# Narrow cross-attention layers: another order of the steps of a visit on three engines

### What does this kernel compute?

```python
def _L2_xattn_ref(x, y, Wq, bq, Wk, bk, Wv, bv, Wo, bo):
    D_EMBED, D_CROSS, D_ATT, N_HEADS = (256, 192, 256, 16)
    ...
    q = _split_heads(x @ Wq + bq)
    k = _split_heads(y @ Wk + bk)
    v = _split_heads(y @ Wv + bv)
    scale = 1.0 / math.sqrt(D_HEAD)
    scores = jnp.einsum('bhqd,bhkd->bhqk', q, k) * scale
    weights = jax.nn.softmax(scores, axis=-1)
    out = jnp.einsum('bhqk,bhkd->bhqd', weights, v)
    ...
    return out @ Wo + bo
```

### Which lines change?

On TensorE a visit's order was scores, weighted values, (shift), values, first maxima, keys, second maxima; it becomes first maxima, scores, second maxima, keys, weighted values, (shift), values. ScalarE and VectorE are put in a matching order, and values are projected 10 visits ahead where they were 9.

```diff
@@ maxima_uses
+                yield from [(c, k, "m0"), (c, k, "m1")] * exists(c, k, 8)
                 yield from [(c, k, "shift")] * (k == 6 and -1 <= c < BATCH - 1)
-                yield from [(c, k, "m0"), (c, k, "m1")] * exists(c, k, 8)
@@ TensorE
                 project_keys(0, -2, 5, 9)
+                project_values(0, -2, 5, 9)
 
                 def body(i, c, v):
+                    max_part(i, c, v, 8, 0)
                     if c >= 0:
                         scores(i, c, v)
-                        if c or v:
-                            pool_values(i, c, v, 1)
+                    max_part(i, c, v, 8, 1)
+                    project_keys(i, c, v, 10)
+                    if c >= 0 and (c or v):
+                        pool_values(i, c, v, 1)
                     if v == 6 and -1 <= c < BATCH - 1:
                         shift_rows(i, c, v)
-                    project_values(i, c, v, 9)
-                    max_part(i, c, v, 8, 0)
-                    project_keys(i, c, v, 10)
-                    max_part(i, c, v, 8, 1)
+                    project_values(i, c, v, 10)
@@ ScalarE
                 keys_out(0, -2, 5, 9)
+                values_out(0, -2, 5, 9)
@@ ScalarE, a visit, after the exponentials
-                    values_out(i, c, v, 9)
+                    keys_out(i, c, v, 10)
                     split_context(i, c, v, 11)
-                    keys_out(i, c, v, 10)
+                    values_out(i, c, v, 10)
@@ VectorE
                 def body(i, c, v):
+                    max_part(i, c, v, 8, 0)
+                    max_part(i, c, v, 8, 1)
+                    split_context(i, c, v, 11)
                     if v == 0 and c >= 1:
                         take_pooled(i, c - 1)
                     if v == 6 and -1 <= c < BATCH - 1:
                         shift_out(i, c, v)
                     if c >= 0:
                         add_tiles(i, c, v)
-                    max_part(i, c, v, 8, 0)
-                    split_context(i, c, v, 11)
-                    max_part(i, c, v, 8, 1)
```

### Where does the old version spend its time?

One profiled execution on the slowest core, in us unless ns is written; L12 is line 12 of the kernel. 1 busy time (PEld: TensorE's weight loads), 2 busy tenths in 40 slices (PEclk: granted clock), 3 DMA queues, 4 the chain that ended last, 5 costly groups with the idle time before them and its releaser, 6 DMA issues. The chain is left out here.

```text
span 5217.2 us, 105214 instructions
## 1 busy us (share of the span) xinstructions
PE 4335.3 (83%) x41600; PEld 3396.4 (65%) x41676; DVE 3160.3 (61%) x5361; ACT 2315.9 (44%) x4075; POOL 1096.7 (21%) x813
## 2 busy tenths in 40 slices
PE   6999999999986337999977999998697999994167
PEld 4676767676753225888845788886485888884055
DVE  4777777777735664444343667765465667666833
ACT  2454545454523112444332666664334666662033
POOL 1334344444314420000030011100321011100022
PEclk9999999999987667999988999999798999997578
DMA  2111111111100003433100111110011111112075
GB/s 65 39 44 39 45 38 46 38 45 39 47 19 16 4 12 93 112 111 110 45 28 26 42 39 38 38 40 19 11 45 41 38 39 39 38 38 97 2 285 173
DMA packets 223148, 276.87 MB, mean 53 GB/s; under 512 B 34148, under 2 KB 192619, under 8 KB 221804
## 3 DMA queue, kind: packets, MB, share of 16 engines
q1 hardware_dynamic: 215820, 251.65, 16.3%
q0 software_dynamic: 6880, 18.85, 1.7%
HBM read 250.86 MB, written 29.88 MB: 54 GB/s over the span
## 5 line engine op out<-in xcount | busy, mean ns | idle before, releaser
L534 POOL TENSOR_TENSOR b_e_sum<-b_e_sum,b_e 128x1024 f32<-128x1024 f32 (+1 forms) x176 | 422.4, 2400 | 738.6 <-ACT b_e L740 738.6
L1247 DVE TENSOR_REDUCE b_max_parts<-b_maxima 128x4 f32<-128x1024 f32 (+1 forms) x448 | 497.7, 1111 | 112.0 <-PE b_maxima L1089 101.8
L839 DVE TENSOR_TENSOR b_eL<-b_e,b_eH 128x1024 fp32r<-128x1024 f32 (+1 forms) x208 | 446.0, 2144 | 120.5 <-ACT b_eH L743 119.1
L1216 ACT ACTIVATE b_e<-b_scores 128x1024 f32<-128x1024 f32 (+1 forms) x416 | 405.1, 1021 | 149.5 <-PE b_scores L1110 149.5
L740 ACT ACTIVATE b_e<-b_pair 128x1024 f32<-128x1024 f32 (+1 forms) x208 | 212.9, 1024 | 434.0 <-PE b_pair L603 434.0
L1259 DVE TENSOR_TENSOR b_e_of_both<-b_e 128x1024 f32<-128x1024 f32 x192 | 235.2, 1225 | 279.9 <-ACT b_e L1216 279.9
L792 DVE TENSOR_REDUCE b_max_parts<-b_pair 128x1 f32<-128x1024 f32 (+1 forms) x256 | 252.1, 987 | 209.9 <-PE b_pair L577 209.9
L603 PE MATMUL b_pair<-b_qH,b_kHX 128*128 128x512 f32 (+1 forms) x832 | 346.2, 416 | 5.0 <-DVE b_qS L807 2.6
L1062 PE MATMUL b_kv<-b_cX,b_w_hi 128*128 128x256 f32 (+1 forms) x896 | 260.4, 302 | 94.5 <-ACT b_values L1202 72.2
L1106 PE MATMUL b_scores<-b_q_of_pair,b_keys 32*128 32x128 f32 x6656 | 315.2, 301 | 8.8 <-ACT b_e L1216 7.5
L180 PE MATMUL b_proj<-w_out,feat_T 128*128 128x256 f32 (+1 forms) x528 | 144.2, 421 | 189.3 <-PEq L87 189.3
(11 more groups left out here) (542 smaller groups left out, 11724.1 us busy)
## 6 DMA issues: line engine op xcount, KB each, us to landing
b_raw<-in_ctx_tiles_dram SPq DMA_DIRECT2D x192, 256.0 KB, 2.8
b_raw<-in_ctx_tiles_dram SPq DMA_DIRECT2D x208, 224.0 KB, 2.5
b_w<-in_l_experts_dram SPq DMA_DIRECT2D x64, 384.0 KB, 10.8
b_ctx_for_stats<-in_ctok_dram SPq DMA_DIRECT2D x96, 193.0 KB, 2.5
b_ctx_tok<-in_ctok_dram SPq DMA_DIRECT2D x96, 192.0 KB, 2.7
b_xT<-in_ctxT_dram SPq DMA_DIRECT2D x48, 256.0 KB
slots_x<-zero_rows SPq DMA_DIRECT2D x94, 128.0 KB, 1.8
b_x_in<-slots_x SPq DMA_DIRECT2D x94, 128.0 KB, 2.9
```

What stands on the lines that cost most here:

```text
L534: nc.gpsimd.tensor_tensor(es[0:KT[n], u, :], es[0:KT[n], u, :], e[0:KT[n], s, :], ALU.add).then_inc(es_added, 1)
L839: nc.vector.tensor_tensor(eL[r, s, :], e[r, s, :], eH[r, s, :].bitcast(F32), ALU.subtract).then_inc(eL_ready, 1)
L1216: nc.scalar.activation(e[0:n, s, o, :].rearrange("p (c r n) -> p r c n", c=KD, r=PAIRS), Q[0:n, :, o, :, :], ACT.Exp).then_inc(exp_done, 1)
L1247: nc.vector.tensor_reduce(mx[:, half * 4:half * 4 + 4, (v + ahead) % VISITS], M[:, :, :].rearrange("p x (y n) -> p (x y) n", y=2)[:, :, 0: ...
```

### What were the times without the change?

| what | value |
|---|---|
| time, median of 3 | 5219.63 us (5219.52 to 5234.64) |
| the profiled execution: own time, span | 5219.0 us, 5217.2 us |
| busy over the span: PE, DVE, ACT, POOL | 83%, 61%, 44%, 21% |
| scores of the two narrow layers run | from 2887.7 us; last one at 4748.3 us |
| stretch 3100 to 3200 us: PE, DVE, ACT busy, granted clock | 94.65, 69.72, 62.35 us of 100; 1.00 |
| stretch 3700 to 3800 us: PE busy, granted clock | 71.79 us of 100; 0.78 |
| stretch 2700 to 2800 us: PE busy, granted clock | 78.47 us of 100; 0.86 |
| from a batch's `q_of_pair` to the next one's | 3135.74 to 3183.12 us |
| VectorE, once a batch: reciprocal (L1301), take_pooled (L1278, two), pairs (L1282, two) | 0.95; 0.42 each; 0.43 and 0.42 us |
| VectorE, first split of a short tile (L1238, 128x128) | 1.15 us |

### What happened to the run time?

Change in run time: +4.4%.

The changed kernel takes 5458.12 us (5455.11 to 5463.78), beside 5227.14 us for the kernel before: a ratio of 1.0442, 95% interval 1.0418 to 1.0467, so 231 us slower.

A forecast was written before the change was run, and what follows sets the result against it. A loop through the single maxima buffer was to bound the narrow layers: seven 7.4 us turns, 52.0 us, with once-a-batch work and short-tile corrections 54.5 us per batch; 7.1 us more times 32 gives 5447 us. Predicted 5440 us, 5330 to 5530.

The forecast's parts named there:

- What the change was to win: TensorE's waits in both narrow layers, mostly before the key projection: about 2.8 us per batch, 89 us over 32 batches.
- Size of a turn: One turn of the loop through the single maxima buffer: 7.4 us, where TensorE's own work is 6.6; seven make 52.0 us.
- The clock: Aside that more idle TensorE could lower its clock (0.80 to 0.86 in stretches busy 71 to 78%), lengthening the batch further.
- Number of batches: Both narrow layers taken as 32 batches, each 7.1 us longer: 227 us.
- The other side: VectorE's splits find their copies earlier, reduction hides behind scores, waits vanish: 5131 us; chance of faster 0.08.

### Why was the prediction right?

**Main cause.** The new order is slower because it closes a loop over three engines through the single maxima buffer: second maxima, key projection (TensorE), key evacuation, context copy (ScalarE), split, addition, reduction of the next first maxima (VectorE), next second maxima. From the first to the last scores the two layers lost 188 of the 231 us, and TensorE waited 106.9 us for those reductions in one layer, where it had waited 7.5. With ScalarE's copy alone moved to the head of the visit the kernel took 5207 us, 0.997 of the kernel before; with VectorE's addition alone put ahead of its split 5292 us, 1.014; with both 5242 us, 1.0015. Moving the copy opens the loop; moving the addition takes its 1.2 us out of a turn of 7.2 us, which is then shorter than the 6.6 us that a visit took before. The two savings don't add, so neither engine's order is the cause by itself.

**What the change was to win.** The prediction said that TensorE's wait before the key projection, until ScalarE has emptied the buffer of the values, would vanish: it did, from 72.2 us in both layers to 1.5. It put all waits between visits at 89 us at most; the loop gave back more than that.

**Size of a turn.** The loop was added up from rows of the kernel before, 7.4 us for an ordinary visit and 54.5 us for a batch. A batch is 54.7 us, and that close agreement is luck, two errors that cancel:

- *The turns: 2.0 us a batch too dear.* With 32 matmuls of zeros in TensorE's longest gap (2.69 us, before the second maxima of a batch's second visit), some batches run at full clock throughout, and they take 52.5 us, not 54.5. Every turn of a batch has something of its own in it; put together from steps of two turns of the changed kernel, 3196 to 3210 us, an ordinary one would take 7.2 us (an estimate). The sum had 0.54 us for the second maxima, as they take ahead of the scores in the kernel before; ahead of the keys they take 0.37. The reduction and its release take 1.27 us for 1.33. Seven times 0.2 us is some 1.5 of the 2.0. The rest is once-a-batch work. One piece of it is the short tile's split, carried over at its 1.16 us of before. It had then run beside `q_bf`, the masked queries that GpSimd writes (`q_bf` 3142.90 to 3146.21 us; split 3145.20 to 3146.36). After the change it starts at 3199.69 us, with `q_bf` running from 3197.37 to 3199.76, and takes 0.29 us.
- *The clock: named but not priced.* An aside said that idleness could lower it (from stretches whose clock was 0.78 to 0.86), and the sum had nothing for it. It falls to 0.50 for some 3.4 us at or after the 2.69 us gap in all 28 batches that have it, and at or after a second gap, of 2.13 us, in 22 of them. Filling the 2.69 us gap with zeros brought back about 41 us; 54.7 less 52.5 makes 2.2 us a batch for both falls.

**Number of batches: too many, and the lead-in left out.** The prediction took all of the change from 32 equal batches (7.1 us times 32 = 227 us). But only 13 of a layer's 16 batches lengthen by about 7.3 us: the first goes from 48.2 to 50.7 us, the fifteenth, in which the projections ahead run out, from 44.4 down to 42.2, and the last not at all. So the two layers lost 188 us from the first to the last scores, and 26 times 7.3 us is 190. Another 42 us came from the lead-ins, 22.3 and 19.6 us, which the prediction did not mention. That 188 and 42 make 230, beside its 227, is luck as well.

In the lead-in there are no scores between the two halves of the maxima and no weighted values between keys and values, and TensorE waits for more of the releases. Waits in the first layer's lead-in (waited for, us in total, times, longest), kernel after, and then the kernel before:

```profile
PE b_maxima L1089 <- DVE b_max_parts L1249: 10.0, 8, 1.4
PE b_kv L1062 <- DVE b_cX L1242: 9.8, 1, 9.8
PE b_kv L1075 <- ACT b_keys L1193: 8.1, 9, 0.9
```

```profile
PE b_kv L1062 <- DVE b_cX L1240: 9.8, 1, 9.8
PE b_kv L1075 <- ACT b_keys L1192: 4.0, 8, 0.9
PE b_kv L1062 <- ACT b_values L1202: 2.8, 7, 0.8
PE b_maxima L1150 <- DVE b_neg_max L1269: 1.3, 1, 1.3
PE b_maxima L1089 <- DVE b_max_parts L1247: 0.4, 1, 0.4
```

Busy time of the same lead-in, after and before (start and end, length in us, busy us of PE, PEld, DVE, ACT, POOL with their counts, then granted clock, DMA share, GB/s):

```profile
2836.70:2907.30 70.60, 50.55 (x280) 42.28 (x281) 27.15 (x41) 25.29 (x50) 0.00 (x0) 0.67 0.13 36
```

```profile
2839.40:2887.70 48.30, 39.65 (x265) 33.25 (x265) 25.88 (x40) 22.53 (x46) 0.00 (x0) 0.83 0.19 52
```

The granted clock there is 0.67 instead of 0.83, and TensorE's busy time 50.6 us instead of 39.7 (the change also moved one projection of values into the lead-in). With the context copy at the head of the visit most of it stayed: 62.9 us of lead-in for 48.3. These waits point to TensorE's own new order as the cost here, but no run put that order back alone, so this is argued and not shown.

**The other side.** The way to a faster kernel was put as the split finding its copy earlier. It did not happen by itself, but it is what moving the copy brought about: 5207 us, with a batch of 46.4 us for the 47.4 of before. The 5131 us named for it was not reached: the lead-ins are 29 us longer than before, and TensorE still waits 84.9 us for reductions in the two layers.

### What carries over to other kernels?

When in-order engines share a single buffer, follow each release back through every engine's program order until it returns to where it began: the sum of one turn, from rows of the kernel as it is, bounds the period whatever the busy shares say. Where a new order puts a step that waits for another engine ahead of a step that needs no waiting, look first at what stands behind it; moving one early, cheap instruction (here the context copy) can undo the loop. Price the phases without the steady mix (fill and drain) apart and count how many steady periods are left, and price the clock when new gaps come up in a stream that ran at 1.00.

### What did the runs show of the hardware?

**A gap of 1.3 to 2.7 us inside a dense stream can cost another 1 to 1.6 us in clock.** Changed kernel, from the end of a gap of 2.69 us (start and end, length in us, busy us of PE, PEld, DVE, ACT, POOL with their counts, then granted clock, DMA share, GB/s):

```profile
3186.90:3188.60 1.70, 1.69 (x10) 1.63 (x11) 0.87 (x1) 0.00 (x0) 0.20 (x1) 0.59 0.00 0
3188.60:3190.30 1.70, 1.70 (x14) 1.24 (x17) 0.36 (x1) 0.43 (x2) 0.00 (x0) 0.50 0.00 0
3190.30:3191.00 0.70, 0.70 (x28) 0.64 (x24) 0.00 (x0) 0.67 (x3) 0.00 (x0) 0.77 0.00 0
```

The clock was at 1.00 (2.4 GHz) up to the gap, fell to 0.50 (1.2 GHz) once the matmuls had begun again (in other batches already at the end of the gap), and came back while they ran. No fall follows the gaps of 0.77 to 0.90 us in the same trace, and the 2.13 us gap is followed by one in 22 of 28 batches. Shorter gaps can do it too, but seldom: with VectorE's addition ahead of its split, a fall came within 2.0 us after a gap of 1.34 us in 3 batches, which took 50.2 us where the others took 48.6; with ScalarE's copy moved as well, after a gap of 1.49 us in 8 of 28, which took 48.4 us where the others took 46.9. The Trainium skill's page "TensorE: Matmul & The Clock Gate", section "What's actually happening", says that the gate follows how busy the array has been lately and knows these two levels; the trace agrees. Filling the 2.69 us gap with useless matmuls of zeros makes the kernel faster (1.036 times the kernel before, where it was 1.044).

**GpSimd and VectorE block each other for most of an instruction.** VectorE's addition takes 1.23 us alone. With the context copy at the head of the visit it takes 3.30 us, when it starts at 3197.88 beside GpSimd's masking of the queries (`q_bf`), which runs from 3197.70 to 3200.10; it ends 1.08 us after the `q_bf`, about its own length. The `q_bf` takes 2.40 us there, where it comes first, and 3.31 us in the kernel before, where it starts at 3142.90, 0.14 us behind an addition. The Trainium skill's page "SBUF — State Buffer", section "SBUF: two separate sides", describes the port pair of the two as a lock that is held for a whole instruction, not shared; these rows agree with it.
